# First graph layer: attention logits scattered into two tables instead of one, with a shorter lag and a tree for the row maximum

## The edit

Even tiles are scattered into the old table, odd tiles into a second one of the same size, each with a semaphore of its own, so that a scatter waits for the one two tiles before it. The lag behind the gathers is seven tiles instead of twelve. Both tables are filled at the start, from a blank of half the width that is read twice. Both are loaded (six loads), DVE takes the maximum of the two, and the row maximum is a chain of halving maxima with a small reduction behind it.

```diff
-LATE0 = 12
+LATE0 = 7
+        pair_tables = [table0, nc.dram_tensor("pair_logits_odd", (NODES * NODES, HEADS), F32, kind="Internal").ap()]
+        odd = edge_rows[:, :, :, :].rearrange("p r w n -> p (r w n)")[:, 0:NT * NODES * HEADS].rearrange("p (t n) -> p t n", t=NT)
+        blank = leak[:, 0, 0:6, :].rearrange("p h n -> p (h n)")
+        rowmax = holdf[:, 0:NODES * HEADS // 2]
+        written = [written, gathered[RING1 - 1]]
+        after0[RING1 - 1] = 16 * ET // 2
...
-                sp.wait_ge(written, 16 * ET)
+                for side in written:
+                    sp.wait_ge(side, 16 * ET // 2)
                 sp.wait_ge(count_g, ET)
                 for t in range(NT):
-                    sp.dma_start(big[:, t, :], table0.rearrange("(t p n) h -> t p (n h)", t=NT, p=P)[t]).then_inc(big_loaded[t], 16)
+                    for table, dst in zip(pair_tables, (big, odd)):
+                        sp.dma_start(dst[:, t, :], table.rearrange("(t p n) h -> t p (n h)", t=NT, p=P)[t]).then_inc(big_loaded[t], 16)
...
-            step(pool.memset(big[:, 0, :], NONE), none_ready)
+            step(pool.memset(blank, NONE), none_ready)
...
-            pool.wait_ge(filled, 16 * NT)
+            pool.wait_ge(filled, 16 * 2 * NT)
...
                 pool.wait_ge(logit_r, e // 2 + 1)
-                if e:
-                    pool.wait_ge(written, 16 * e)
-                pool.indirect_dma_start(out=table0, out_offset=bass.IndirectOffsetOnAxis(ap=pair[:, e:e + 1], axis=0),
-                                        in_=logit[:, e, :], in_offset=None).then_inc(written, 16)
+                if e >= 2:
+                    pool.wait_ge(written[e % 2], 16 * (e // 2))
+                pool.indirect_dma_start(out=pair_tables[e % 2], out_offset=bass.IndirectOffsetOnAxis(ap=pair[:, e:e + 1], axis=0),
+                                        in_=logit[:, e, :], in_offset=None).then_inc(written[e % 2], 16)
...
             for t in range(NT):
-                act.dma_start(table0.rearrange("(t p n) h -> t p (n h)", t=NT, p=P)[t], big[:, 0, :]).then_inc(filled, 16)
+                for table in pair_tables:
+                    act.dma_start(table.rearrange("(t p a n) h -> t p a (n h)", t=NT, p=P, a=2)[t],
+                                  blank.unsqueeze(1).to_broadcast([P, 2, NODES * HEADS // 2])).then_inc(filled, 16)
...
-                if g == 6:
-                    dve.wait_ge(filled, 16 * NT)
...
             for t in range(NT):
-                dve.wait_ge(big_loaded[t], 16)
-                step(dve.tensor_reduce(mneg[:, t, :], big[:, t, :].rearrange("p (n h) -> p h n", h=HEADS), AX.X, ALU.max))
+                dve.wait_ge(big_loaded[t], 32)
+                step(dve.tensor_tensor(big[:, t, :], big[:, t, :], odd[:, t, :], ALU.max))
+                width = NODES * HEADS // 2
+                step(dve.tensor_tensor(rowmax[:, 0:width], big[:, t, 0:width], big[:, t, width:2 * width], ALU.max))
+                while width > 3 * HEADS:
+                    width //= 2
+                    step(dve.tensor_tensor(rowmax[:, 0:width], rowmax[:, 0:width], rowmax[:, width:2 * width], ALU.max))
+                step(dve.tensor_reduce(mneg[:, t, :], rowmax[:, 0:width].rearrange("p (n h) -> p h n", h=HEADS), AX.X, ALU.max))
                 step(dve.tensor_scalar(mneg[:, t, :], mneg[:, t, :], -1e30, -1.0, ALU.max, ALU.mult), max_r)
```

## The program it belongs to

```python
def _L0_gnn_ref(x, edges, Wv, bv, Ww, bw, Wa, ba, gamma, beta):
    N, HID, H, HD = 384, 512, 8, 64
    out = (x @ Wv + bv).reshape(n, H, HD).transpose(1, 0, 2)
    e = jnp.concatenate([x[edges[0]], x[edges[1]]], axis=1) @ Ww + bw
    e = e.reshape(-1, H, 2 * HD).transpose(1, 0, 2)
    e = jax.nn.leaky_relu(e, 0.01)
    w = (e @ Wa + ba)[..., 0]
    mat = jnp.full((H, n, n), -jnp.inf, jnp.float32)
    mat = mat.at[:, edges[0], edges[1]].set(w)
    mat = jax.nn.softmax(mat, axis=-1)
    mat = jnp.nan_to_num(mat)
    y = jnp.matmul(mat, out).transpose(1, 0, 2)
    ...
```

## Baseline

| what | value |
|---|---|
| measured, median of 3 | 1831.21 us (1825.83 to 1832.2) |
| the profiled execution | 1830.75 us, span 1829.0 us |
| PE / DVE / POOL busy over the span | 80% / 47% / 22% |
| POOL's scatter waiting for the scatter before it, 76 to 345 us | 43.3 us, 26 times |
| DVE addition of edge rows, 128x1024, L1034 | 1217 ns, 48 times |
| DVE maximum of one third of the table, 128x3072, L1072 | 5.65 us, three times |
| last gather of edge rows issued by POOL | at 272.83 us |
| first exponential of the attention, L727 | at 343.20 us |

### Profiler output for the unedited kernel

The page is one execution under the profiler, slowest core; times in us unless marked ns, Lnnn a source line. Parts: engine busy times, 40 slices in busy tenths (PEclk is TensorE's granted clock), DMA queues, the critical chain, the costliest instruction groups (busy, mean ns, idle before and its releaser), DMA issues.

```text
span 1829.0 us, 18027 instructions
## 1 busy us (share of the span) xinstructions
PE 1465.0 (80%) x5877; PEld 916.7 (50%) x5878; DVE 866.7 (47%) x1772; ACT 569.0 (31%) x1208; POOL 402.6 (22%) x330
## 2 busy tenths in 40 slices
PE   6798774448889997579999985688594979997699
PEld 3354432446666665235555552454274644874244
DVE  2377652564122112256666645774694322662332
ACT  1055431411111111267777732452131210431010
POOL 1377663000000000453445000232000000730000
PEclk9899986567999999779999998899655899998899
DMA  8487761411667433563446001222001245630122
GB/s 282 175 290 227 228 199 51 169 29 53 214 219 262 145 102 116 135 140 76 96 100 156 1 23 52 70 69 86 0 1 34 71 165 168 200 86 23 46 69 86
DMA packets 116168, 215.60 MB, mean 118 GB/s; under 512 B 13296, under 2 KB 55920, under 8 KB 115328
## 3 DMA queue, kind: packets, MB, share of 16 engines
q1 hardware_dynamic: 77760, 112.31, 18.1%
q0 software_dynamic: 29952, 88.30, 17.6%
q10 hardware_dynamic: 8384, 14.07, 2.5%
HBM read 201.08 MB, written 13.57 MB: 117 GB/s over the span
## 4 chain that ended last, share of the span: by engine, by line
PE 59%; DVE 16%; issue 10%; DMA 7%; POOL 4%; ACT 4%; DVEq 0%; POOLq 0%; ACTq 0%; SPq 0%
PE bank L1639 21%; PE bank L1891 8%; PE bank L2149 5%; PE bank L2107 5%; DMA pair_logits<-logit,pair 4%; PE bank L1904 4%; PE bank L1691 2%; PE bank L1801 2%; PE bank L1925 2%; PE bank L1847 1%; DVE work L1329 1%; PE bank L1622 1%; POOL edge_rows L586 1%; PE bank L1739 1%; POOL big L633 1%
## 5 line engine op out<-in xcount | busy, mean ns | idle before, releaser
L574 POOL TENSOR_TENSOR rstd<-varp,half 128x3 f32<-128x3 f32 x12 | 12.5, 1044 | 875.7 <-DVE varp L987 589.4
L1639 PE MATMUL bank<-wring,hold 128*128 128x512 f32 x384 | 176.7, 606 | 7.4 <-DVE hold L1304 7.4
L1639 PE MATMUL bank<-wring,xT 128*128 128x512 f32 x288 | 130.8, 614 | 3.1 <-ACT xT L670 3.1
L1639 PEld LDWEIGHTS bank<-wring,hold 128*128 128x128 f32 x384 | 73.6, 194 | 89.0 <-issue 74.2
L710 ACT ACTIVATE leak<-bank 128x512 f32<-128x512 f32 x96 | 52.1, 594 | 162.2 <-PE bank L1792 162.2
L1622 PE MATMUL bank<-ident,xn 128*128 128x128 f32 x96 | 22.5, 425 | 99.4 <-DVE xn L990 99.4
L1249 DVE SCALAR_TENSOR_TENSOR big<-bank,b1e,big 128x128 f32<-128x128 f32 (+1 forms) x64 | 24.5, 384 | 155.6 <-ACT big L759 155.6
L1792 PE MATMUL bank<-ident,edge_rows 128*128 128x128 f32 x384 | 56.2, 293 | 48.0 <-DVE edge_rows L1036 47.9
L1801 PE MATMUL bank<-leak,wsel 128*8 128x256 f32 x384 | 94.0, 401 | 0.4 <-DVE logit L1052 0.4
L1639 PEld LDWEIGHTS bank<-wring,xT 128*128 128x128 f32 x288 | 56.4, 197 | 74.9 <-issue 70.3
L2149 PE MATMUL bank<-wring,xT 128*128 128x512 f32 x192 | 87.5, 602 | 0.0
(11 more groups left out here) (323 smaller groups left out, 3246.0 us busy)
## 6 DMA issues: line engine op xcount, KB each, us to landing
wring<-in_L_ffn_W SPq DMA_DIRECT2D x64, 512.0 KB, 4.8
more<-in_L_ffn_W SPq DMA_DIRECT2D x48, 512.0 KB, 5.6
wring<-in_L_ffn_experts SPq DMA_DIRECT2D x16, 512.0 KB, 4.4
wring<-in_L_gnn_W SPq DMA_DIRECT2D x12, 512.0 KB, 5.9
pair_logits<-big ACTq DMA_DIRECT2D x3, 1536.0 KB, 9.0
big<-pair_logits SPq DMA_DIRECT2D x3, 1536.0 KB, 10.1
wring<-in_L_gnn_W_rel SPq DMA_DIRECT2D x8, 512.0 KB, 5.2
wring<-in_L_gnn_W_ffn SPq DMA_DIRECT2D x8, 512.0 KB, 4.7
```

The source lines that it names most:

```text
L1639: last = pe.matmul(out, lhs(k), rhs(k), start=(k == 0), stop=(k == n - 1))
```

## Timing with the edit

Change in run time: -0.59%.

The changed kernel takes 1814.88 us (median of 7 runs, 1809.69 to 1820.75); the kernel before took 1830.96 us in its 7 runs, so the two medians are 16.1 us apart. The ratio over the runs is smaller: 0.9941, with a 95% interval of 0.9919 to 0.9962, which is faster by 10.8 us, 7.0 to 14.8 us at the interval's ends. (In 25 later runs, made beside the experiments, the kernel before had medians of 1827.63 and 1825.06 us, so 1830.96 us is somewhat high.) The profiled execution took 1814.88 us, with a span of 1813.2 us against 1829.0.

The account below looks back on a forecast made before the run. GpSimd was taken to set the pace from 150 us to the edge stage's end. Savings of 15 and 20 us, summed as 36, less 10.5 us for load and maximum, gave net 25, taken as 23: 1808 us, range 1798 to 1819.

Parts of the forecast that it names:

- The edge stage: From 150 us to the last logits: scatters waiting two tiles back give about 4.0 us a tile, some 15 us saved.
- The tail: Scatters left after the edge stage: only the last two wait for the last logits, about 5 us; some 20 us saved.
- The load and the maximum: From load to weights: doubled load bound by transfer, only the last piece's maximum behind it; 35 us, 10.5 us lost.
- The rival named as the strongest: Gathers held by DMA traffic, edge stage gains nothing, tail gains 15 us, load and fill cost 20: 1836 us; slower 0.01.

## Review

### Why the prediction had the direction right and the size too large

The forecast was 1808 us, some 23 us faster. The median came out at 1814.88 us, inside the range of 1798 to 1819 us, but the gain by the ratio is 10.8 us (7.0 to 14.8), less than half. In the stages that the forecast summed, the profiles show 16.9 us where it had 25.

**The main cause of the gain is that scatters into two tables do not wait for one another.** In the kernel before, each scatter waited for the one before it to land, which slowed GpSimd during the edge stage and left a queue behind it. With the two tables alone, and the old lag of twelve tiles between a tile's gathers and its scatter, the last logits came 206.0 us behind the first gather instead of 222.1, and the load started 7.6 us behind the last logits instead of 21.2: 29.7 us in all. The changed kernel had 211.2 and 3.9 us, 28.2 us in all. The shorter lag alone, with one table, left the stage at 222.3 us and took 9.2 us off what lies between the last logits and the load. (These are the profiles' figures; the ratios of the three kernels, measured at 1810.75, 1814.88 and 1816.46 us, have overlapping intervals.) The doubled load and the longer maximum took 11.3 us back (24.6 to 35.9 us), which leaves 16.9 us in the traces up to the attention.

**The edge stage: the step that failed.** The forecast was that a tile takes about 4.0 us once a scatter finds its turn free, with 32 tiles behind 150 us, so that the last logits come 15 us earlier; they came 10.9 us earlier, counted from the first gather. It was right that the wait goes and that GpSimd's issues then set the pace: between 90 and 190 us behind the first gather its waits for scatters fell from 15.9 to 1.8 us. Two things were left out of the term.

The first is what the shorter lag costs in this stage, which was put at nothing. The forecast took all that lies ahead of 150 us as unchanged, but with the lag of seven the scatters join GpSimd's order five tiles earlier, and the stretch in which TensorE set the pace ended sooner. The logits of the first 16 tiles came 78.9 us behind the first gather instead of 75.3, and those of the first 20 tiles 96.9 us instead of 90.4. With two tables and the old lag it was 90.0 us, and the stage gained 16.1 us. So the missing 4.1 us of this term are the 3.6 us lost on the first 16 tiles and little more: the last 32 tiles took 132.3 us instead of 146.8, which is 14.5 us less.

That these 14.5 us are so near the forecast 15 is in part luck, for they were not reached at 4.0 us a tile in place of 4.45: the 32 tiles had taken 4.59 us each and now took 4.13. That is the second thing. An issue of GpSimd was taken to last 0.96 to 1.14 us whatever else runs, but an issue that starts while VectorE runs one of its two 1.2 us instructions on the edge rows is held until that instruction ends, and ends some 0.86 us behind it. 42 of the changed kernel's 142 issues were over 1.05 us, and the time beyond 0.96 us each came to 25.5 us; while gathers were still issued the pace was 4.36 us a tile (4.85 before), and only the last eight tiles, at 3.4 us each, brought the mean down. With both VectorE instructions cut to one column 2 issues were long, the excess was 2.0 us, the pace 3.82 us a tile, and the stage took 184.4 us, though 6.6 us of that gain came in the first ten tiles, which took the same 52.6 us in the kernels before and after, and there the cause is open. With the leaky ReLU alone cut, VectorE had as much less to do as with the addition alone cut, and the stage still took 211.5 us against 200.5; so the time for which issues are held counts (26.7 against 16.5 us), and not VectorE's load. The kernel before had nearly as many held issues (45, with 19.6 us of excess). That its waits for scatters covered part of these, and that the holds came onto the path when the waits went, is argued from the timeline and was not tried by itself.

The Trainium skill, page "SBUF — State Buffer", section "Who interferes with whom", says that a VectorE instruction with two inputs in SBUF contends with a GpSimd instruction that reads SBUF, and the page's closing section, "Summary: rules for kernel authors", that of two such instructions the second to issue blocks until the first has finished. For GpSimd the traces agree: issues of the changed kernel that started 0.2 to 1.1 us ahead of the addition took 0.94 to 1.01 us, though they ran on into it, while of the 40 that started inside it 36 were held to its end. For VectorE no blocking shows in the recorded lengths: an addition that starts while an issue is under way takes 1.20 to 1.24 us, as the others do. The first of the two sections also infers that tensor_tensor does not hold up the generation of descriptors. For the indirect transfers of this kernel the measurement differs: with the leaky ReLU cut to one column, all 41 long issues started inside a tensor_tensor.

**The tail: right in kind, 2.7 us too large, and put down to the wrong cause in part.** The forecast was that 25 us of scatters in a row shrink to 5 us, since with a lag of seven and two in flight only the last two scatters wait for the last logits. From last logits to load it was 21.2 us and became 3.9 us, 17.3 us less. The 25 us were counted from 293.2 us, but the last logits of the kernel before came at 297.3 us, so 4.1 us stood in both this term and the edge stage's. The sum had a slip besides: 15 and 20 us are 35, not 36. But the lag is not needed for it: with the lag back at twelve and two tables the tail was 7.6 us and the stage 5.2 us shorter, and the kernel took 1810.75 us. With the lag of seven and one table the tail was 12.0 us, for four scatters of 2.85 us still stood in a row. The shorter lag puts five more scatters ahead of GpSimd's last gather, and in a stage that GpSimd sets this cost 5.2 us in the profiles where the tail saved 3.7.

**The load and the maximum: size right by luck, reason wrong.** The forecast was 35 us, with the transfer as the limit and only the last piece's maximum behind it; it took 35.9 us. The first piece landed about 10.8 us after the load began, and then VectorE worked without a wait: its three pieces began at 299.10, 307.43 and 315.77 us, 8.33 us apart, and the last transfer had landed by 313.9 us, 22.8 us after it was issued. (From 299 to 310 us the transfers ran at 429 GB/s, above the 373 GB/s that the forecast took as the most.) So 10.8 + 3 x 8.33 = 35.8 us. The 8.3 us a piece was forecast; that it would stand three times in the sum was not. In a piece the maximum of the two tables is 3.36 us, and the tree with its small reduction 1.76 + 2.69 + 0.18 = 4.63 us, where the plain reduction took 5.64 us: the tree alone saves about 1 us a piece and the second table costs 3.4 us.

**Behind the attention** the prediction had no term, and none is due to the change. One later stretch of unchanged code took 404.5 us in the profile before and 410.6 us after, with TensorE busy 6.9 us longer for the same matmuls at a granted clock of 0.92 instead of 0.93; of five other runs with both tables three took 404.7 us or less there and two 407.9 and 409.9 us. Ahead of the first gather the profile after is 2.1 us shorter, which no other run repeats. So the two profiles gain 16.9 us in the stages touched and 2.1 us ahead of them, lose 3.2 us behind, and their spans differ by 15.8 us; the ratio over all runs says 7 to 15 us. The medians of the first seven runs each differ by 16.1 us; against the kernel before's later medians of 1827.63 and 1825.06 us the changed kernel is 12.8 and 10.2 us faster. Why the ratio lies below the 16.9 us of the stages is open beyond this wandering of a few microseconds.

The rival named as the strongest, 1836 us because the gathers are held by DMA traffic and the stage gains nothing, did not come. The stage gained 10.9 us, and in the run with the most traffic, both VectorE instructions cut, with 276 GB/s at a share of 0.85, the issues were the shortest. One part of it was true: the short lag did cost the stage some microseconds.

### What to carry to other kernels

Before a wait is taken away from an engine that issues transfers, count what the engine's own instructions will take once nothing stands before them, and look at whether they take the same time whatever another engine runs at their start: a hold that is covered by a wait may cost its full length when the wait is gone. Sort long instructions by the moment at which they start, against the other engine's instructions, and not only by the moment at which they end. A lag and a second buffer that aim at the same tail are not added up: try each alone, and count what a shorter lag moves into the stage before the tail. When two terms of a sum follow each other in time, let the second start at the very moment at which the first ends.

### What the runs showed of the hardware that was not expected

- An indirect transfer of 128 rows mostly takes GpSimd 0.94 to 1.01 us to issue, but up to 2.25 us if it starts inside, or up to 0.16 us ahead of, a 128x1024 f32 instruction of VectorE with two inputs in SBUF. Both forms held it: tensor_tensor (41 issues with the leaky ReLU cut to one column) and scalar_tensor_tensor (31 issues with the addition cut). A held issue ends 0.80 to 0.90 us behind the instruction's end.
- Of two such instructions 0.03 us apart only the first shows as holding, because the issue that it held ends so late that the next one starts at the second's very end. That is why a replacement of the second told nothing of it: its own hold came to light when the first was cut.
- With no gathers between them, scatters into two tables leave at 2.85 us a pair, where scatters into one table take 2.85 us each.
